# Turning x1 before its mean is known, and dividing exponentials ahead of their transposes, in a one-core perceiver layer

## The chip, the cores and the metric

The kernel runs on one core of a Trainium2 chip. The metric is the device time of one execution in microseconds, as the median of several executions; the same program is also executed once under the hardware profiler. TensorE (PE in the rows) multiplies and transposes, VectorE (DVE) and ScalarE (ACT) do the element-wise work, GpSimd (POOL) converts types, and SyncE (SP) issues nearly all transfers.

## The reference

Three sub-layers follow each other on 2 x 64 tokens of width 1024, each with a residual:

```python
x = x + xattn(layernorm(x), ctx)      # q(x) @ q(ctx): both fake-quantised to 8 bits, ctx is 2 x 1024 x 1024
x = x + attn(layernorm(x))            # Wq, Wk, Wv, rotary, causal softmax, Wo; 32 heads of 32, 8 KV heads
x = x + ffn(layernorm(x))             # int8 weights with scales, bias, rank-16 LoRA
```

In the attention, `scores = q k / sqrt(32)` with a causal mask, `attn = softmax(scores)`, `ctx = attn v`, `out = ctx @ Wo.T`. The division by the row sum of the exponentials may be done before or after the product with v; the layernorm before it is `(x - mean) / sqrt(var + eps)`, and its division may be put off to the rotary tables and to v, since q, k and v are linear in it. Its mean may not be put off, but it may be subtracted before or after the transpose.

## The kernel before, in words

All 128 tokens (2 batches of 64) stand on the 128 partitions. TensorE contracts over partitions, so each matrix product needs the activations transposed into 8 tiles of 128 x 128.

**Cross product.** `ctx` comes in 7 pieces of 1 MB and a last one in two halves (`LAST_PIECES`, 512 columns each). VectorE (`quantise`) rounds batch 0 and, for the last two pieces, ScalarE (`quantise_second`) batch 1; TensorE (`cross`) accumulates into banks 2 and 3. VectorE then makes `x1` in two halves, each with its row sum, and `centre` gives `mean` and, with ScalarE's `centre_last`, `nrm = x1 - mean`. `transpose_centred` turns `nrm` in three pieces (2, 2 and 4 tiles); ScalarE copies the first two to `nT`, VectorE the third. `keep_warm(WARM_1)` puts three matmuls whose result nobody reads between the cross product and the transposes.

**Attention.** Heads are split into two halves a = 0, 1, each of four groups r (score banks 2 to 5) and four query tiles i. TensorE's order is written out by hand: keys (`project` with `wk`), queries(0), transposed keys, all eight steps of the values with `wv`, transposed queries(0), then scores(0), with queries(1) spread between as cover. `open_scores(r)` writes the mask into a score bank by a matmul with the identity, 256 columns for each half of heads, so it stands twice in the order. `shift` takes the row maximum off (VectorE), `exponent` is ScalarE's, `transpose_exp` turns the raw exponentials, `take_pT` copies them, and `attend` multiplies with `v2`, which ScalarE fills with four copies of 64 rows. The row sums go their own way: `inverse_sums` (VectorE) adds up, inverts and widens them to `rinvX`, `transpose_inverse` (TensorE, 4 transposes) turns them, `take_inverse` (ScalarE) copies them to `ripS`, and `normalise` (VectorE) multiplies the attended values by them into `cT`.

**Output and feed-forward.** `output(a, j, k0, k1)` multiplies `cT` with `wo` in three column pieces; parts for a = 0 serve as cover during the second half of the attention. ScalarE (`sum_wo`) and VectorE (`row_sum`) sum rows of `wo`, which give the mean of the next layernorm. Then come `transpose_x2` and `product`, the feed-forward in a high and a low part.

SP issues all loads in one order ahead of time: x, ctx, tables, `wk`, `wq` 0, small ones, `wq` 1, `wv`, `wq` 2, `wq` 3, then, once `ctx` is quantised, `wo`, `qwT`, bias and scales, each 1 MB but the last two.

Of the kernel before, what the change touches and what calls it, by code (L numbers as in the profile page):

```python
# [13 lines left out]
P = 128  # L14
B, T, E = 2, 64, 1024
# [16 lines left out]
WARM_A, WARM_B, WARM_0, WARM_1 = 9, 3, 2, 3  # L32
# [16 lines left out]
LAST_PIECES = [slice(0, HALF), slice(HALF, E)]  # L49
OUT_PIECES = [(0, HALF // 2), (HALF // 2, HALF), (HALF + HALF // 2, HALF // 2)]  # L50
# [17 lines left out]
def build(nc, x, ctx_in, ctx_last, params, consts, wk_in, wv_in, wq_in, wo_in, qwT, aT, bT, bias, scales, out):  # L68
    with ExitStack() as es:
# [40 lines left out]
        maskb = sb("maskb", [P, G, T], BF16)  # L110
# [3 lines left out]
        mean = sb("mean", [P, 3], F32)  # L114
        sqsum = sb("sqsum", [P, 3], F32)
# [10 lines left out]
        ripS = x0r[:, :].rearrange("p (a i t) -> p a i t", a=A, i=G)  # L126
        rinvX = sb("rinvX", [P, A, HALF], F32)
# [26 lines left out]
        qT = turned[:, 0:E].rearrange("p (k t) -> p k t", k=KT)  # L154
        cT = turned[:, E:2 * E].rearrange("p (k t) -> p k t", k=KT)
# [9 lines left out]
        XT = [None, [bank[0], bank[6], bank[1]], [bank[2], bank[3], bank[4]]]  # L165
# [6 lines left out]
        PTP = [bank[2], bank[4]]  # L172
        CTP, RIP = [[bank[0], bank[1]], [bank[3], bank[5]]], [bank[6], bank[7]]
        WOP = [bank[0], bank[1], bank[6]]
# [40 lines left out]
        s_cen = sem("centred")  # L215
        s_cena = sem("last_piece_centred")
        s_nt = sem("norm_transposed")
        s_nTa = sem("nT_first_half_ready")
        s_nTb = sem("nT_second_half_ready")
# [21 lines left out]
        s_rX = sem("rinvX_ready")  # L241
        s_rt = sem("rinv_transposed")
        s_rip = sem("rinv_transposed_copied")
        s_cT = sem("cT_ready")
# [19 lines left out]
        def ctx_words(b, k, cols):  # L264

            width = cols.stop - cols.start
            at0 = unit(b, k) * E + cols.start if k < KT - 1 else unit(0, k) * E + B * cols.start + b * width
            return raw[:, at0:at0 + width]
# [20 lines left out]
        def _(sp):  # L289
# [11 lines left out]
            for c in range(4):  # L301
# [10 lines left out]
            sp.wait_ge(s_u8a, 1 + len(LAST_PIECES))  # L312
# [12 lines left out]
        def _(act):  # L325
# [8 lines left out]
            def squares(i):  # L334

                if i == 1:
                    act.wait_ge(s_cen, 2)
                    act.wait_ge(s_cena, 1)
                else:
                    act.wait_ge(s_x2, len(WO_PIECES))  # L340
                nc.scalar.activation(sq_out, nrm[:, :], ACT.Square, accum_out=sqsum[:, i:i + 1]).then_inc(s_sq, 1)

            def centre_last(i, src):

                act.wait_ge(s_mean, i)
                nc.scalar.activation(nrm[:, HALF:E], src[:, HALF:E], ACT.Identity,
                                     bias=mean[:, i:i + 1]).then_inc(s_cena, 1)
# [23 lines left out]
            nc.scalar.activation(maskb[:, :, :], cst[:, C_MASK:C_MASK + T].unsqueeze(1).to_broadcast([P, G, T]),  # L371
                                 ACT.Copy).then_inc(s_mb, 1)
# [19 lines left out]
            def take_pT(a, j):  # L392
                act.wait_ge(s_pt, 2 * a + j + 1)
                nc.scalar.activation(pT[:, a, 2 * j:2 * j + 2], PTP[j][:, :], ACT.Copy).then_inc(s_pT, 1)

            def take_inverse(a):
                act.wait_ge(s_rt, a + 1)
                nc.scalar.activation(ripS[:, a], RIP[a][:, :], ACT.Copy).then_inc(s_rip, 1)

            def sum_wo(k):  # L400
                act.wait_ge(s_wo[k // 2], 16)
                if k >= 3:
                    act.wait_ge(s_ws, k - 2)
                nc.scalar.activation(unused[k % 2], wo[:, k, :], ACT.Copy,
# [3 lines left out]
            act.wait_ge(s_v, 1)  # L408
            act.wait_ge(s_nw, 8)
            for b in range(B):  # L410
                toks = slice(b * T, (b + 1) * T)
                for x in range(2):
                    nc.scalar.activation(v2[x * T:(x + 1) * T, b, :], VP[toks, 0:2 * P], ACT.Copy,
                                         scale=rs[toks, 1, 4:5]).then_inc(s_v2, 1)
            sum_wo(0)
            exponent(0, 0)
            exponent(0, 1)
            take_pT(0, 0)
            take_pT(0, 1)
            take_inverse(0)  # L420
            for k in (2, 3, 4):
                sum_wo(k)
            take_queries(1)
            sum_wo(5)
            exponent(1, 0)
            exponent(1, 1)
            take_pT(1, 0)
            take_pT(1, 1)
            take_inverse(1)
# [43 lines left out]
        def _(dve):  # L473
# [17 lines left out]
            def centre(i, src, pieces):  # L491

                total = psum[:, i, 0:1]
                dve.wait_ge(s_x1, pieces)
                nc.vector.tensor_scalar(mean[:, i:i + 1], total, psum[:, i, pieces - 1:pieces], -1.0 / E,
                                        ALU.add, ALU.mult).then_inc(s_mean, 1)
                dve.wait_ge(s_mean, i)
# [560 lines left out]
```

## Time and profile before

| | us |
|---|---|
| median of 3 runs (87.77 to 87.85) | 87.80 |
| the profiled execution, its own time | 87.89 |
| its span in the trace | 86.1 |
| TensorE busy | 74.3 |
| VectorE busy | 54.0 |
| ScalarE busy | 32.1 |
| GpSimd busy | 23.2 |

The profiled execution took 1.79 us more than its span; that part lies outside the records. In the timeline and chain rows the first number is the start in us from the span's start, the second the length in us, followed by the engine, the line of the kernel, and what was written from what; "x4" counts records. A product of f32 data leaves two records for each matmul (two passes), so "x16" are eight matmuls. What stands in square brackets is the idle time before a row, and who ended it.

### The profile page before, as it was taken

Reading aid. Unit: us, or ns where it says so; the run is one execution under the profiler, and the core shown is the slowest. Engines: PE = TensorE matmul, PEld = TensorE weight load, DVE = VectorE, ACT = ScalarE, POOL = GpSimd, SP = SyncE. Lnnn points to the kernel's source line nnn. Section 1 sums busy time; section 2 is a strip of 40 time slices with the busy share of each in tenths; the row PEclk is TensorE's granted clock in tenths of the full one; section 3 lists DMA queues with packets and bytes.
Section 4 is the critical chain, followed back from the end, with each engine's and each line's share of the span. In section 5 each row is a group of like instructions: output and inputs, shape, how many; then the busy total and the mean of one; then the engine's idle time right before and its main releaser. Section 6 shows DMA issues by size and latency. Waiting matters only on the chain.

```text
span 86.1 us, 1355 instructions
## 1 busy us (share of the span) xinstructions
PE 74.3 (86%) x534; PEld 44.5 (52%) x534; DVE 54.0 (63%) x113; ACT 32.1 (37%) x56; POOL 23.2 (27%) x17
## 2 busy tenths in 40 slices
PE   0029589997999899999999999999899999999950
PEld 0013053552344785446866555466478648786840
DVE  4488999987367556004406994898953428668670
ACT  2400441000571980001059749752649703460000
POOL 7990049900000006991000000079910000000000
PEclk9999999999999999999999999999999999999999
DMA  2999999999999999999999999930000000000122
GB/s 21 338 365 424 426 426 430 426 423 419 356 428 419 413 419 425 415 419 417 415 417 413 411 394 355 399 131 13 0 0 0 8 0 0 0 0 0 61 78 105
DMA packets 5878, 22.83 MB, mean 265 GB/s; under 512 B 624, under 2 KB 2288, under 8 KB 4208
## 3 DMA queue, kind: packets, MB, share of 16 engines
q1 hardware_dynamic: 5584, 22.68, 66.0%
q10 hardware_dynamic: 288, 0.07, 0.4%
q8 instruction: 4, 0.07, 0.3%
q14 instruction: 2, 0.02, 0.1%
HBM read 22.22 MB, written 0.52 MB: 264 GB/s over the span
## 4 chain that ended last, share of the span: by engine, by line
PE 63%; DMA 21%; DVE 6%; SPq 4%; ACT 2%; issue 1%; ACTq 0%
PE bank L795 25%; DMA raw<-ctx_dram 21%; PE bank L869 13%; PE bank L962 9%; PE bank L761 3%; SPq L294 3%; PE bank L822 2%; PE bank L833 2%; DVE ctxq L632 2%; DVE rmax L630 2%; ACT ctxq L362 1%; PE bank L846 1%; PE bank L789 1%; PE bank L811 1%; PE bank L854 1%
## 5 line engine op out<-in xcount | busy, mean ns | idle before, releaser
L869 PE MATMUL bank<-raw,turned 128*128 128x512 f32 (+2 forms) x48 | 15.3, 455 | 0.0
L795 PE MATMUL bank<-wq,nT 128*128 128x512 f32 x32 | 14.9, 599 | 0.0
L560 DVE TENSOR_SCALAR ctxq<-raw,sc,par 128x1024 uint8<-128x1024 f32 (+1 forms) x15 | 12.3, 870 | 3.0 <-DMA raw<-ctx_dram 1.8
L736 PE MATMUL bank<-warmb 128*128 128x512 bf16 x17 | 6.9, 555 | 5.9 <-DVE stats L526 5.9
L761 PE MATMUL bank<-ctxq,shift_parts 128*64 128x512 f16 x64 | 10.4, 406 | 0.9 <-DVE ctxq L560 0.6
L869 PEld LDWEIGHTS bank<-raw,turned 128*128 128x128 f32 x48 | 8.6, 190 | 4.6 <-issue 4.0
L795 PEld LDWEIGHTS bank<-wq,nT 128*128 128x128 f32 x32 | 5.7, 190 | 5.1 <-issue 5.0
L453 POOL TENSOR_SCALAR x0r<-xs,rowsum 128x1024 f32<-128x1024 f32 x1 | 5.1, 5125 | 5.5 <-DVE rowsum L573 5.5
L736 PEld LDWEIGHTS bank<-warmb 128*128 128x128 bf16 x17 | 1.9, 127 | 9.0 <-issue 8.9
L761 PEld LDWEIGHTS bank<-ctxq,shift_parts 128*64 128x64 f16 x64 | 3.5, 115 | 6.0 <-DVE ctxq L560 2.6
L362 ACT ACTIVATE ctxq<-raw,par,sc 128x512 uint8<-128x512 f32 (+1 forms) x3 | 2.9, 959 | 9.8 <-DMA raw<-ctx_dram 9.2
L761 PE MATMUL bank<-ctxq,q1T 128*64 128x512 f16 x32 | 6.4, 395 | 0.0
L469 POOL CAST qwa<-raw 128x2048 fp32r<-128x2048 int8 x3 | 5.6, 1898 | 0.0
L605 DVE TENSOR_TENSOR ctxq<-bank,rot_tab 128x512 f32<-128x512 f32 x2 | 1.4, 692 | 6.6 <-PE bank L795 6.6
L630 DVE TENSOR_REDUCE rmax<-bank 128x8 f32<-128x512 f32 x4 | 2.7, 687 | 4.2 <-PE bank L822 4.2
L455 POOL CAST bF<-bTs 128x1024 fp32r<-128x1024 f32 x1 | 1.0, 1037 | 15.9 <-DMA bTs<-bT_dram 15.9
L285 POOL MEMSET ctxq<- 128x2048 f32 x3 | 5.3, 1808 | 0.0
L962 PE MATMUL bank<-qwa,n_hi 128*128 128x288 f32 (+2 forms) x24 | 5.2, 332 | 0.0
L463 POOL CAST qwa<-aTs 128x128 fp32r<-128x128 f32 x1 | 0.3, 296 | 17.4 <-issue 17.4
L459 POOL TENSOR_TENSOR bF<-bTs,bF 32x1024 fp32r<-32x1024 f32 x2 | 4.8, 2398 | 0.2
L962 PE MATMUL bank<-qwa,n_lo 128*128 128x288 f32 (+2 forms) x24 | 4.6, 326 | 0.0
L962 PEld LDWEIGHTS bank<-qwa,n_hi 128*128 128x128 f32 x24 | 3.7, 191 | 0.5 <-issue 0.3
(116 smaller groups left out, 116.7 us busy)
## 6 DMA issues: line engine op xcount, KB each, us to landing
raw<-ctx_dram SPq DMA_DIRECT2D x7, 1024.0 KB, 12.2
wq<-wq_dram SPq DMA_DIRECT2D x4, 1024.0 KB, 22.2
raw<-wo_dram SPq DMA_DIRECT2D x4, 1024.0 KB, 21.8
raw<-ctx_last_dram SPq DMA_DIRECT2D x2, 512.0 KB, 19.3
wk<-wk_dram SPq DMA_DIRECT2D x1, 1024.0 KB, 22.7
wv<-wv_dram SPq DMA_DIRECT2D x1, 1024.0 KB, 21.1
raw<-qwT_dram SPq DMA_DIRECT2D x1, 1024.0 KB, 21.6
xs<-x_dram SPq DMA_DIRECT2D x1, 512.0 KB, 3.7
```

The source lines that it names most:

```text
L285: engine.memset(words, HALF_FILL).then_inc(s_fill[c], 1)
L362: nc.scalar.activation(ctx_bytes[:, u * E:(u + 1) * E, 0][:, cols], ctx_words(1, k, cols), ACT.Identity, scale=sc[:, 1:2], bias=par[:, Z2: ...
L453: nc.gpsimd.tensor_scalar(x0r[:, :], xs[:, :], rowsum[:, 1:2], 0.0, ALU.add, ALU.add).then_inc(s_x0r, 1)
L459: nc.gpsimd.tensor_tensor(bF[rows, :], bTs[rows, :], bF[rows, :], ALU.subtract).then_inc(s_bF, 1)
L469: nc.gpsimd.tensor_copy(*wide(piece)).then_inc(s_qwf, 1)
L560: nc.vector.tensor_scalar(to[:, cols], ctx_words(b, k, cols), sc[:, 1:2], par[:, Z2:Z2 + 1], ALU.mult, ALU.add).then_inc(s_u8, 1)
L630: nc.vector.tensor_reduce(top, s4, AX.X, ALU.max).then_inc(s_max, 1)
L736: nc.tensor.matmul(spare[:, 0:HALF], warmb[:, 0:P], warmb[:, :], start=True, stop=True)
L761: last = nc.tensor.matmul(XP[j][toks, 0:c1 - c0], lhsT(toks), ctxq[:, at0 + c0:at0 + c1], start=(k == 0 and n == 0), stop=(k == KT - 1 and ...
L795: last = nc.tensor.matmul(dst, nT[:, k, :], weight(k), start=(k == 0), stop=(k == KT - 1))
L869: last = nc.tensor.matmul(WOP[j][:, 0:n], cT[:, k, :], wo_row[:, k, row0:row0 + n], start=(k == 0), stop=(k == KT - 1))
L962: last = nc.tensor.matmul(FFP[j][:, 0:width], src[:, k, :], qwa[:, k, first:first + width], start=(n == 0 and k == 0), stop=(n == 1 and k ...
```

## The change

What it does, part by part:

- **Head.** `keep_warm(WARM_1)` is gone. ScalarE's rounding of the last `ctx` piece is cut from two steps of 512 columns to four of 256, and `cross` of that piece as well. `x1` is transposed as it is, the first four tiles as soon as its first half is there. The mean is written 128 columns wide (`mean_wide`), transposed too (`transpose_mean`), and VectorE adds it to the transposed tiles: `nT = x1T + mean^T`. ScalarE copies `x1T` out of its banks in two steps, and squares `x1` with the mean as a bias. The score banks are opened once, 512 columns wide, with a mask copy of 512 columns.
- **Probabilities.** `probabilities(a, j)` sums, inverts and multiplies the exponentials in place, ahead of `transpose_exp`, which now waits for it. `inverse_sums`, `transpose_inverse`, `take_inverse` and `normalise` are gone; `cT` is now a plain copy, by ScalarE for three of the four pieces, by VectorE for the last.
- **Order.** The values move from ahead of the scores to between and behind the exponentials' transposes; `wv` is loaded one place later. Scores(1) stand right behind `attend(0)`. `v2` is filled with one copy of 128 rows and two of 64. `row_sum` takes rows 3, 6 and 7, `sum_wo` 0, 1, 2, 4 and 5.
- **Tail.** The last two high-part matmuls of the second product piece stand ahead of the LoRA matmuls.

```diff
-WARM_A, WARM_B, WARM_0, WARM_1 = 9, 3, 2, 3
+WARM_A, WARM_B, WARM_0 = 9, 3, 2
...
-                if c == 1:
+                if c == 2:
                     sp.dma_start(wv[:, :, :], wv_in).then_inc(s_wv, 16)
...
-                quantise_second(KT - 1, cols)
+                for c0 in (cols.start, cols.start + QUARTER):
+                    quantise_second(KT - 1, slice(c0, c0 + QUARTER))
...
-            centre_last(1, x1)
-            for j, (k, n) in enumerate(PIECES[0:2]):
-                act.wait_ge(s_nt, j + 1)
-                nc.scalar.activation(nT[:, k:k + n, :], XT[1][j][:, 0:n * P], ACT.Copy).then_inc(s_nTa, 1)
+            for j, done in enumerate((1, 3)):
+                act.wait_ge(s_nt, done)
+                nc.scalar.activation(x1T[:, 4 * j:4 * j + 4, :], XT[1][j][:, :], ACT.Copy).then_inc(s_x1T, 1)
...
+            def take_attention(a, x):
+                act.wait_ge(s_c, a + 1)
+                nc.scalar.activation(cT[:, 4 * a + x:4 * a + 4:2, :],
+                                     CTP[a][x][:, 0:2 * P].rearrange("p (m t) -> p m t", m=2), ACT.Copy).then_inc(s_cT, 1)
+
+            def take_values():
+                act.wait_ge(s_v, 1)
+                act.wait_ge(s_nw, 8)
+                nc.scalar.activation(v2[:, 0, :], VP[:, 0:2 * P], ACT.Copy, scale=rs[:, 1, 4:5]).then_inc(s_v2, 1)
+                for x in range(2):
+                    toks = slice((1 - x) * T, (2 - x) * T)
+                    nc.scalar.activation(v2[x * T:(x + 1) * T, 1, :], VP[toks, 0:2 * P], ACT.Copy,
+                                         scale=rs[toks, 1, 4:5]).then_inc(s_v2, 1)
...
+            def turn_and_centre():
+
+                dve.wait_ge(s_x1, len(LAST_PIECES))
+                nc.vector.tensor_scalar(mean_wide[:, :], psum[:, 1, 0:1].to_broadcast([P, P]), psum[:, 1, 1:2], -1.0 / E,
                                         ALU.add, ALU.mult).then_inc(s_mean, 1)
+                dve.wait_ge(s_nt, 2)
+                for j, (k, n) in enumerate(PIECES):
+                    dve.wait_ge(s_x1T, 1 if j < 2 else 2)
+                    nc.vector.tensor_tensor(nT[:, k:k + n, :], x1T[:, k:k + n, :],
+                                            MTP[:, 0:P].unsqueeze(1).to_broadcast([P, n, P]), ALU.add).then_inc(s_nT, 1)
...
+            def probabilities(a, j):
+
+                n = 2 * a + j + 1
+                dve.wait_ge(s_exp, n)
+                nc.vector.tensor_reduce(rsum[:, a, 2 * j:2 * j + 2], eS[:, a, 2 * j:2 * j + 2], AX.X,
+                                        ALU.add).then_inc(s_sum, 1)
+                dve.wait_ge(s_sum, n)
+                nc.vector.reciprocal(rinv[:, a, 2 * j:2 * j + 2], rsum[:, a, 2 * j:2 * j + 2]).then_inc(s_inv, 1)
+                dve.wait_ge(s_inv, n)
+                e4 = eS[:, a, 2 * j:2 * j + 2]
+                nc.vector.tensor_tensor(e4, e4, rinv[:, a, 2 * j:2 * j + 2].unsqueeze(3).to_broadcast([P, 2, G, T]),
+                                        ALU.mult).then_inc(s_p, 1)
...
             def transpose_exp(a, j):
 
-                pe.wait_ge(s_exp, 2 * a + j + 1)
+                pe.wait_ge(s_p, 2 * a + j + 1)
...
-            product(0, n_hi, 1, 2, 6)
+            product(0, n_hi, 1, 2, KT)
```

TensorE from the end of the cross product to the keys, before. `warmb` is the operand of the kept-warm matmuls, `maskb` with `identb` opens a score bank, `cst` with `nrm` (or `x`, `mean_wide`) is a transpose:

```order
L761 MATMUL bank<-ctxq,q1T 64x512 x2
L736 MATMUL bank<-warmb 128x512 x3
L800 MATMUL bank<-maskb,identb 128x256 x4
L789 MATMUL bank<-cst,nrm 128x128 x8
L795 MATMUL bank<-wk,nT 128x256 x8
```

The same place after the change:

```order
L762 MATMUL bank<-ctxq,q1T 64x256 x2
L788 MATMUL bank<-cst,x 128x128 x4
L804 MATMUL bank<-maskb,identb 128x512 x3
L795 MATMUL bank<-cst,mean_wide 128x128
L788 MATMUL bank<-cst,x 128x128 x4
L804 MATMUL bank<-maskb,identb 128x512
L799 MATMUL bank<-wk,nT 128x256 x8
```

The warm matmuls are gone, half of the transposes stand ahead of the mean, and one more transpose, the mean's, stands ahead of the other half.

TensorE from the values to the last of queries(1), before. `cst` with `ctxq` is the transpose of queries (L811) or exponentials (L833), `kT` with `turned` the scores, `cst` with `rinvX` the transposed inverse sums, `ctxq` with `v` is `attend`:

```order
L795 MATMUL bank<-wv,nT 128x256 x8
L811 MATMUL bank<-cst,ctxq 128x128 x4
L795 MATMUL bank<-wq,nT 128x512
L822 MATMUL bank<-kT,turned 64x64 x32
L795 MATMUL bank<-wq,nT 128x512 x3
L833 MATMUL bank<-cst,ctxq 128x128 x4
L795 MATMUL bank<-wq,nT 128x512
L833 MATMUL bank<-cst,ctxq 128x128 x4
L795 MATMUL bank<-wq,nT 128x512
L854 MATMUL bank<-cst,rinvX 128x128 x4
L846 MATMUL bank<-ctxq,v 32x2x64 x16
L795 MATMUL bank<-wq,nT 128x512 x2
```

After the change, from scores(0) (L830) to scores(1) (L830 again); L841 turns the exponentials, L819 the queries, L854 is `attend`:

```order
L830 MATMUL bank<-kT,turned 64x64 x32
L799 MATMUL bank<-wq,nT 128x512 x2
L799 MATMUL bank<-wv,nT 128x256 x2
L799 MATMUL bank<-wq,nT 128x512 x3
L799 MATMUL bank<-wv,nT 128x256
L841 MATMUL bank<-cst,ctxq 128x128 x4
L799 MATMUL bank<-wv,nT 128x256
L841 MATMUL bank<-cst,ctxq 128x128 x4
L799 MATMUL bank<-wv,nT 128x256 x2
L819 MATMUL bank<-cst,ctxq 128x128 x4
L854 MATMUL bank<-ctxq,v 32x2x64 x16
L830 MATMUL bank<-kT,turned 64x64 x32
```

All of queries(1) now stands ahead of the exponentials' transposes, the values end two matmuls behind them, and nothing stands between the values' end and scores(1) but transposed queries and `attend`.

ScalarE in the same stretch, before, from the copied queries (L385) through the four copies of the values (L413), a sum of `wo` rows (L404), two exponentials, two copies of turned exponentials and the copy of the inverse sums:

```order
L385 ACTIVATE turned<-bank 128x512
L413 ACTIVATE v<-bank,rs 64x256 x4
L404 ACTIVATE q,raw<-raw 128x1024
L389 ACTIVATE ctxq<-ctxq 128x512 x2
L394 ACTIVATE ctxq<-bank 128x512 x2
L398 ACTIVATE x0r<-bank 128x512
```

And after:

```order
L383 ACTIVATE turned<-bank 128x512
L387 ACTIVATE ctxq<-ctxq 128x512
L412 ACTIVATE q,raw<-raw 128x1024
L387 ACTIVATE ctxq<-ctxq 128x512
L412 ACTIVATE q1T,raw<-raw 128x1024
L392 ACTIVATE ctxq<-bank 128x512 x2
L402 ACTIVATE v<-bank,rs 128x256
L405 ACTIVATE v<-bank,rs 64x256 x2
L383 ACTIVATE turned<-bank 128x512
L396 ACTIVATE turned<-bank 128x2x128 x2
```

The copies of the values now stand behind everything of the first half, and the second half's queries are copied behind them.

## Rows read from the trace of the kernel before

**Rows 1.** The page: TensorE's granted clock in 40 slices, 9 is full.

```profile
PEclk9999999999999999999999999999999999999999
```

**Rows 2.** The chain that ended last, in order of time: start, length, what.

```profile
51.20 0.44 PE bank L854 x4
...
56.97 0.44 PE bank L800 x4
...
65.06 6.23 PE bank L869 x20
...
78.00 0.09 issue
```

**Rows 3.** Timeline from 25 to 30 us, all engines.

```profile
25.02 0.82 ACT L362 ACTIVATE ctxq<-raw,par,sc 128x512 uint8<-128x512 f32 x1 [0.52 <-DMA raw<-ctx_last_dram]
...
25.98 0.62 PE L761 MATMUL bank<-ctxq,shift_parts 128*64 128x512 f16 x4
...
26.75 0.82 PE L736 MATMUL bank<-warmb 128*128 128x512 bf16 x3
26.85 0.75 DVE L586 SCALAR_TENSOR_TENSOR x<-bank,sc,x0r 128x512 f32<-128x512 f32 x1 [0.51 <-PE bank L761]
...
27.65 0.21 DVE L495 TENSOR_SCALAR mean<-psum 128x1 f32<-128x1 f32 x1
...
28.78 0.66 ACT L376 ACTIVATE nT<-bank 128x256 f32<-128x256 f32 x2 [0.16 <-PE bank L789]
...
29.31 3.69 PE L795 MATMUL bank<-wk,nT 128*128 128x256 f32 x16
```

**Rows 4.** The page's DMA issues: count, size, us from issue to landing.

```profile
wk<-wk_dram SPq DMA_DIRECT2D x1, 1024.0 KB, 22.7
wv<-wv_dram SPq DMA_DIRECT2D x1, 1024.0 KB, 21.1
```

**Rows 5.** Timeline of SP's issues.

```profile
6.25 1.97 SPq L299 DMA_DIRECT2D wk<-wk_dram  x1
...
16.87 0.44 SPq L309 DMA_DIRECT2D wv<-wv_dram  x1
```

**Rows 6.** Timeline from 43 to 57 us, the first half of the attention.

```profile
43.38 0.60 PE L811 MATMUL bank<-cst,ctxq 128*128 128x128 f32 x4
...
44.01 0.60 ACT L385 ACTIVATE turned<-bank 128x512 f32<-128x512 f32 x1 [3.51 <-PE bank L811]
44.51 1.94 ACT L413 ACTIVATE v<-bank,rs 64x256 f32<-64x256 f32 x4
...
44.77 1.06 PE L822 MATMUL bank<-kT,turned 32*64 32x64 f32 x64
...
45.87 0.69 DVE L630 TENSOR_REDUCE rmax<-bank 128x8 f32<-128x512 f32 x1 [3.88 <-PE bank L822]
...
47.92 0.69 DVE L632 TENSOR_TENSOR ctxq<-bank,rmax 128x512 f32<-128x512 f32 x1
...
51.56 0.67 PE L846 MATMUL bank<-ctxq,v 64*32 64x128 f32 x32
...
52.37 0.76 DVE L651 TENSOR_TENSOR turned<-bank,x0r 128x256 f32<-128x256 f32 x2 [0.50 <-PE bank L846]
...
54.18 0.69 DVE L605 TENSOR_TENSOR ctxq<-bank,rot_tab 128x512 f32<-128x512 f32 x1 [1.06 <-PE bank L795]
...
55.57 0.69 DVE L612 TENSOR_TENSOR ctxq<-ctxq 128x512 f32<-128x512 f32 x1
```

**Rows 7.** Groups of instructions by form: busy us, mean ns of one, idle before.

```profile
L362 ACT ACTIVATE ctxq<-raw,par,sc 128x512 uint8<-128x512 f32 x2 | 1.6, 817 | 0.5 <-DMA raw<-ctx_last_dram 0.5
...
L362 ACT ACTIVATE ctxq<-raw,par,sc 128x1024 uint8<-128x1024 f32 x1 | 1.2, 1244 | 9.2 <-DMA raw<-ctx_dram 9.2
...
L641 DVE RECIPROCAL rinv<-rsum 128x16 f32<-128x16 f32 x2 | 0.5, 253 | 0.1
```

**Rows 8.** Timeline of VectorE in the tail, the second piece's scaling.

```profile
81.14 0.75 DVE L703 SCALAR_TENSOR_TENSOR ctxq<-bank,rs,raw 128x512 f32<-128x512 f32 x1 [0.73 <-PE bank L962]
```

More of the change, by code:

```diff
@@ L114, in build @@
         mean = sb("mean", [P, 3], F32)
+        mean_wide = sb("mean_wide", [P, P], F32)
+        mean1 = mean_wide[:, 0:1]
         sqsum = sb("sqsum", [P, 3], F32)
@@ L409, in _ @@
[L409 to L415, printed above, removed]
             exponent(0, 0)
+            sum_wo(0, 0)
             exponent(0, 1)
+            sum_wo(1, 1)
             take_pT(0, 0)
             take_pT(0, 1)
-            take_inverse(0)
@@ L760, in cross @@
                         at0 = unit(b, k) * E
-                        last = nc.tensor.matmul(XP[j][toks, 0:c1 - c0], lhsT(toks), ctxq[:, at0 + c0:at0 + c1],
-                                                start=(k == 0 and n == 0), stop=(k == KT - 1 and n == 2))
-                if k == KT - 1:
-                    last.then_inc(s_xp, 1)
+                        last = nc.tensor.matmul(XP[j][toks, at:at + c1 - c0], lhsT(toks), ctxq[:, at0 + c0:at0 + c1],
+                                                start=(k == 0 and n == 0),
+                                                stop=(k == KT - 1 and n == 2 and c1 == LAST_PIECES[j].stop))
+                return last
             for k in range(KT - 2):
                 pe.wait_ge(s_u8, B * (k + 1))
-                for j in range(len(LAST_PIECES)):
-                    cross(k, j)
+                for j, cols in enumerate(LAST_PIECES):
+                    cross(k, j, cols.start, cols.stop)
             keep_warm(WARM_0, bank[6])
@@ L821, in scores @@
                                 rows, toks = slice(r * DH, (r + 1) * DH), slice(b * T, (b + 1) * T)
-                                last = nc.tensor.matmul(SCO[r][toks, i * T:(i + 1) * T], qT[rows, 4 * a + i, toks],
+                                last = nc.tensor.matmul(SCO[r][toks, (G * a + i) * T:(G * a + i + 1) * T], qT[rows, 4 * a + i, toks],
                                                         kT[rows, a, toks], start=False, stop=True,
@@ L845, in attend @@
                             dst = CTP[a][x][r * DH:(r + 1) * DH, 0:2 * P].rearrange("p (m t) -> p m t", m=2)
-                            last = nc.tensor.matmul(dst[:, :, toks], v2[rows, b, heads], pT[rows, a, r, :, toks],
+                            last = nc.tensor.matmul(dst[:, :, toks], v2[rows, x ^ b, heads], pT[rows, a, r, :, toks],
                                                     start=(b == 0), stop=True, skip_group_check=True)
                 last.then_inc(s_c, 1)
-            def transpose_inverse(a):
-                pe.wait_ge(s_rX, a + 1)
-                for i in range(G):
-                    last = nc.tensor.transpose(RIP[a][:, i * P:(i + 1) * P], rinvX[:, a, i * P:(i + 1) * P], ident)
-                last.then_inc(s_rt, 1)
             def output(a, j, k0, k1):
@@ L914, in _ @@
             scores(0)
-            queries(1, 1, 4)
-            transpose_exp(0, 0)
+            queries(1, 3, 4)
             pe.wait_ge(s_wq[3], 16)
             queries(1, 4, 5)
+            values(2, 4)
+            queries(1, 5, KT).then_inc(s_q, 1)
+            values(4, 5)
+            transpose_exp(0, 0)
+            values(5, 6)
             transpose_exp(0, 1)
-            queries(1, 5, 6)
-            transpose_inverse(0)
-            pe.wait_ge(s_v2, 2 * B)
+            values(6, KT).then_inc(s_v, 1)
+            pe.wait_ge(s_rk, 3)
+            transpose_queries(1)
+            pe.wait_ge(s_v2, 3)
             attend(0)
-            queries(1, 6, KT).then_inc(s_q, 1)
+            pe.wait_ge(s_qT, 2)
+            scores(1)
             pe.wait_ge(s_cT, 2)
```

214 lines of the change are left out of this document (92 added, 122 removed).

## The prediction

> **What bounds the kernel now.** I read the page first, then the chain of waits, then the timeline of the stretches the diff touches. The page gives TensorE 74.3 of 86.1 us busy, and from the keys on it is more than that: the keys start at 29.31 [rows 3], and from there to the last feed-forward matmul at 83 us the chain stays on TensorE but for hand-overs. So a matmul taken out there is worth its own length, if the engine doesn't wait instead. The window I account for runs from the keys' start, 29.31, to the first `output(1, 0)` matmul. That one lies within the row of 20 records that starts at 65.06 in the chain [rows 2]; its timeline start is 64.99, and one hand-over of 0.10 and two matmuls of 0.43 lie ahead, so it starts at 65.95. Ahead of the keys the bound is the last `ctx` transfer and then a relay of engines: VectorE's x1 at 26.85, mean at 27.65, transposes, copies at 28.78 [rows 3].
>
> **Unit costs.** The keys' 8 matmuls of 256 columns stand 0.43 apart (3.69 for all, with the last one's drain) [rows 3]; 512 columns of f32 cost 0.86. Four transposes cost 0.44, four openings of 256 columns 0.44 [rows 2]. Scores cost 0.99 on TensorE (44.77 to the next product) and `attend` 0.60 (51.56 to 52.16) [rows 6].
>
> **Part 1, the head.** *Quarter steps.* ScalarE takes 0.817 for 512 columns and 1.244 for 1024, so a column costs 0.83 ns and an instruction 0.39 [rows 7]; 256 columns take 0.60 (worked out from these two). The two steps that end the piece then take 0.60 + 0.60 + 0.02 = 1.23 instead of 0.82, from 25.02 on. The matmuls of the first quarter (0.32) run inside it; those of the last start at 26.25 + 0.14 = 26.39 (the lag that stands between 25.84 and 25.98 now [rows 3]) and end at 26.71, where the whole step now ends at 25.98 + 0.64 = 26.62. So I charge +0.09. If ScalarE overlapped the two by 0.10, as its two short copies do that take 0.66 together [rows 3], it would be 0.00. I take no overlap because four copies with a per-row scale, as these have, take 1.94 for four of 0.47 [rows 6]. The Trainium skill ("ScalarE: Activation LUTs", the section on what a table load costs) says that back-to-back activations overlap by about 93 ns; by it the charge would be near 0, and the copies of the values below 0.2 shorter. The row with the scales shows no such overlap. The skill's "VectorE: DVE Perf Modes" (section on the TRN2 errata) advises tiles of 512 elements or more because the fixed part is paid for each instruction, which speaks against this edit, as the row does.
>
> *Mean and transposes.* The second half of x1 then ends at 27.70 and `mean_wide` at about 28.03: 128 columns instead of one, between 0.21 (the row for one column [rows 3]) and 0.35; I take 0.29. The warm matmuls (26.75) go and their place is taken by four transposes (0.44) and three openings (0.64), done by 27.8, ahead of the mean. One transpose and its drain take some 0.4, VectorE's first sum of 256 columns 0.42, so the keys' operand is ready at 28.9; ScalarE has copied the first `x1T` tiles by then. Later tiles: the last sum needs `x1T` 2 (about 29.4) and ends near 30.1; the keys want it at 30.7.
>
> *What is late next.* The keys also need `wk`. It is issued at 6.25 [rows 5] and lands 22.7 later [rows 4], at 28.95. No edit moves this transfer. So the keys start at 29.0 whatever the relay gains: **-0.31**, between -0.36 and 0.
>
> *Opening the banks once*: 4 x 256 columns leave TensorE's order behind the keys: **-0.44** [rows 2]; the extra 256 columns ahead of the keys stand where TensorE waits for the mean.
>
> **Part 2, the two transposed inverse sums**: 2 x 0.44 gone [rows 2], **-0.88**. So work shrinks by 1.32, and what decides is how much the new waits give back.
>
> **Part 3, the order up to scores(1).** Until the queries' transposes nothing waits: `wq` 2 takes the slot of `wv`, which is issued at 16.87 and lands 21.1 later, at 38.0 [rows 4, 5], before it is used at 39.6; the values, one slot later, are wanted at 42.6. TensorE: keys' transposes 39.39 (now 39.70, less 0.31), + 0.22, three of queries(1) 2.57, transposes 0.44, two of the values 0.86 = 43.48, and 0.09 of hand-over as now: scores(0) at 43.57. Then 0.99, five of queries(1) 4.29, six of the values 2.57 and two sets of transposes 0.88 give 52.30, if the transposes of the exponentials don't wait.
>
> They don't. VectorE starts 1.10 behind the scores and needs 2.74 for both shifts (45.87 to 48.61) [rows 6], so to 47.41. `probabilities` is a sum of 0.69, an inversion of at most 0.25 [rows 7] and a product of 0.69 (the nearest row is the SBUF sum at 55.57 [rows 6]), with gaps 1.69: ready at 49.10 and 50.79. TensorE reaches them at about 50.1 and 51.0.
>
> Behind them stands rotate(2), 2.08 long (54.18 to 56.26 [rows 6]), done at 52.87: **TensorE waits 0.57** there, then needs 0.44. But ScalarE is later still. It can copy the values only at 52.30 + 0.22 = 52.52. Three copies at 0.485 (four take 1.94 [rows 6]) take 1.46, to 53.98. `attend(0)` then starts at 54.05 (a **second wait, 0.68**) and ends at 54.65; ScalarE copies the queries by 54.6 and, with the 0.16 that stands between such a copy and the scores now (44.61 to 44.77 [rows 6]), scores(1) start at 54.77. So at this place 1.25 of waits plus 0.12 replace what the cover did.
>
> **Part 4, from scores(1) to `output(1, 0)`.** Scores 0.99 to 55.76. ScalarE's two copies of the attended values start 0.81 behind `attend` (52.37 against 51.56 now [rows 6]) and end at 55.5, just hidden. Output: 4 x 0.86 + 3 x 0.43 = 4.72, and 0.10 of hand-over, to 60.58. VectorE: 55.87 + 2.74 + 0.03 + 1.69 = 60.33, hidden by 0.2. Transposes 0.44, two outputs 0.86, to 61.88; the second probabilities are ready at 60.33 + 1.66 = 62.0, so after a wait of 0.15 the transposes (0.44) start at 62.05. Two outputs 0.86 and a hand-over 0.1 put `attend(1)` at 63.46; 0.60, 0.1 and one output of 0.43 lead to 64.6. The copies of `cT` start 0.81 behind `attend(1)` again and take 0.39 (one of 256 columns, half of 0.66 and the overlap), so they are ready at 64.66, and `output(1, 0)` starts at 64.75: a third small wait. Against 65.95 this is **-1.20**.
>
> **Tail.** Everything behind is TensorE-bound and relative. The two moved matmuls fill the 0.09 ahead of the LoRA matmuls [rows 2]: **-0.09**; VectorE's `add_lora` comes 0.34 later, which its 0.73 of idle time ahead of the next piece at 81.14 [rows 8] takes up; without it the 0.34 would come on top.
>
> **Sum.** Span 86.1 - 1.20 - 0.09 = 84.8; own time 87.89 - 1.29 = 86.6; the median stands 0.09 below the profiled execution, so **86.5 us**. By parts: -0.31 start, -1.32 work, +0.34 net of new waits over old ones.
>
> **Rivals.**
> 1. *The waits at 52 to 55 us are larger.* The chain from the last values matmul to scores(1) is ScalarE's alone: each 0.1 more in the copies, or a product with a broadcast operand at twice its 0.69 (four of them, of which the ones ahead of rotate(2) and of the second half's last transposes count, 0.7 to 1.4), comes straight onto the path. Against it: no VectorE row of this width on two operands is over 0.69. Time 87.0 to 87.5. Chance 0.17.
> 2. *The waits are smaller:* ScalarE overlaps its copies, the drains are shorter, rotate(2) hides. 0.4 to 0.6 less: 86.0. Chance 0.14.
> 3. *TensorE's clock falls*, the case on the other side. The granted clock is full in all slices [rows 1], and nothing in the stretch from 26.7 to 29.0 is then a long matmul but the openings; at 52.3 to 55.8 there are two waits with only transposes, `attend` and scores around them. If the clock went from 2.4 to 1.2 GHz in either, each us of work costs another: for 2 to 4 us, 88.5 to 90.5. It decides as soon as the new gaps (0.6 and 0.7) are enough; against it, it holds the full clock now through stretches of transposes, `attend` and scores as well, and each gap is under 1 us. Chance 0.06.
> 4. *The gain is lost elsewhere* (a transfer or GpSimd at a fixed time): 87.6 to 87.9. Nothing in the chain behind 66 us waits for one now. Chance 0.03.
>
> My forecast, 86.2 to 86.9, has 0.60.
>
> **How the numbers follow.** Rivals 1 and 2 are inside the range, 3 and 4 outside: 85.9 to 87.4. A measurement tells about 0.2% from no change, that is 87.6 and below for faster. Faster 0.90 (forecast, rival 2, nearly all of rival 1), within 0.2% 0.03, slower 0.07.
>
> **What would show it.** The keys should start at 29.0 with `wk`'s landing as the releaser, not `nT`; if they start earlier, `wk`'s landing was read wrongly. Ahead of `attend(0)` there should be two idle gaps on TensorE, for VectorE's rotation and for ScalarE's `v2`, 1.25 together; scores(1) should start at 54.8 on ScalarE's copy. `output(1, 0)` should start near 64.75. Wrong would be: transposes of exponentials that wait at 50 us, a product in `probabilities` over 0.8, or a clock below full in any slice.

## The result, and the profile after

The changed kernel took 87.35 us (87.27 to 87.45, 4 runs) against 87.81 (87.77 to 87.85), a ratio of 0.9950 with the interval 0.9936 to 0.9963. So it is 0.46 us faster, where 1.3 were forecast. The profiled execution took 87.30 with a span of 85.5, against 87.89 and 86.1.

The keys started as forecast. In the timeline around 28 us (start, length, engine, line, what; idle time and its releaser in brackets), the mean is written 128 wide in 0.29, turned at 27.82, added at 28.18, and the keys wait for `wk`:

```profile
24.97 1.09 ACT L360 ACTIVATE ctxq<-raw,par,sc 128x256 uint8<-128x256 f32 x2 [0.22 <-DMA raw<-ctx_last_dram]
...
26.68 0.75 DVE L590 SCALAR_TENSOR_TENSOR x<-bank,sc,x0r 128x512 f32<-128x512 f32 x1 [0.48 <-PE bank L762]
...
27.47 0.29 DVE L498 TENSOR_SCALAR mean_wide<-psum 128x128 f32<-128x128 f32 x1
...
28.18 0.75 DVE L503 TENSOR_TENSOR nT<-turned,bank 128x256 f32<-128x256 f32 x2 [0.42 <-PE bank L795]
...
29.04 3.72 PE L799 MATMUL bank<-wk,nT 128*128 128x256 f32 x16 [0.46 <-DMA wk<-wk_dram]
```

These answer to [rows 3]. The two quarters took 1.09 in all and x1's second half started at 26.68 instead of 26.85: a gain, not the charge of 0.09. (0.05 of the 0.17 is the last `ctx` piece, whose rounding started at 24.97 instead of 25.02.)

The first half of the attention came out as forecast in sum, but with the two waits shared out otherwise (timeline of the same kernel, 52 to 56 us, against [rows 6]):

```profile
52.64 0.42 PEld L819 LDWEIGHTS bank<-cst,ctxq 128*128 128x128 f32 x4 [0.37 <-DVE ctxq L614]
...
52.71 0.47 ACT L402 ACTIVATE v<-bank,rs 128x256 f32<-128x256 f32 x1 [0.27 <-PE bank L799]
...
53.21 0.96 ACT L405 ACTIVATE v<-bank,rs 64x256 f32<-64x256 f32 x2
...
54.23 0.67 PE L854 MATMUL bank<-ctxq,v 64*32 64x128 f32 x32 [0.92 <-ACT v L405]
...
54.85 1.06 PE L830 MATMUL bank<-kT,turned 32*64 32x64 f32 x64
```

Scores(1) start at 54.85, forecast 54.77. The queries' transposes start at 52.65 instead of 52.87: VectorE's rotation is done at 52.59 (51.90 + 0.69), so TensorE hardly waits for it, and the bracket of 0.37 is that of the weight loads (PEld), which overlap the matmuls. The wait for `v2` is longer instead, 0.92 against 0.68, and `attend(0)` starts at 54.23 instead of 54.05. ScalarE's copies decide in both accounts.

The second half is where it parts. The same timeline from 56 to 63 us:

```profile
56.23 6.02 POOL L473 CAST qwa<-raw 128x2048 fp32r<-128x2048 int8 x3 [2.68 <-DMA raw<-qwT_dram]
...
59.55 0.95 DVE L647 TENSOR_TENSOR ctxq<-ctxq,rinv 128x512 f32<-128x512 f32 x1
...
61.37 1.43 DVE L647 TENSOR_TENSOR ctxq<-ctxq,rinv 128x512 f32<-128x512 f32 x1
...
62.85 0.66 PE L841 MATMUL bank<-cst,ctxq 128*128 128x128 f32 x4 [0.71 <-DVE ctxq L647]
```

VectorE's product of exponentials and inverse sums took 0.69 twice in the first half and 0.95 and 1.43 in the second, and TensorE waited 0.71 for the last one; the four transposes behind that wait then took 0.66 on the chain, against 0.44 where nothing is waited for. GpSimd's three casts of the int8 weights ran across both. The chain that ended last puts `output(1, 0)` at 65.61 (forecast 64.75, before 65.95), and shows what it passed through:

```profile
59.55 0.95 DVE ctxq L647
...
61.37 1.44 DVE ctxq L647
62.80 0.04 issue
62.85 0.66 PE bank L841 x4
63.51 0.87 PE bank L872 x4
64.37 0.60 PE bank L854 x32
64.97 0.63 PE bank L872 x2
65.60 0.00 issue
65.61 5.41 PE bank L872 x16
...
76.81 1.39 PE bank L962 x6
78.19 0.47 PE bank L987 x2
78.67 3.75 PE bank L962 x24
```

In the tail the LoRA pair costs 0.47 on the chain instead of 0.09 + 0.71; from the transpose ahead of it to the last matmul (76.58 to 82.42, before 76.84 to 82.98) 0.30 was gained, where 0.09 was forecast.

### The profile page after: what moved, and what is told of

Read it like the earlier page. It is cut to its first block, busy times and chain, and to the rows that moved or that the text cites. A ratio compares the mean times of both kernels' runs of the same rounds, so it can differ in the third digit from the quotient of the medians.

```text
span 85.5 us, 1351 instructions
## 1 busy us (share of the span) xinstructions
PE 70.7 (83%) x530; PEld 43.0 (50%) x532; DVE 56.2 (66%) x114; ACT 32.1 (38%) x57; POOL 23.6 (28%) x17
## 4 chain that ended last, share of the span: by engine, by line
PE 53%; DMA 26%; DVE 9%; SPq 6%; ACT 2%; issue 1%
DMA wk<-wk_dram 26%; PE bank L799 25%; PE bank L872 10%; PE bank L962 9%; SPq L296 4%; DVE ctxq L647 3%; PE bank L830 2%; PE bank L841 2%; DVE ctxq L634 2%; DVE rmax L632 2%; PE bank L854 1%; DVE rsum L641 1%; ACT v L405 1%; PE bank L882 1%; SPq L299 1%
## 5 line engine op out<-in xcount | busy, mean ns | idle before, releaser
L762 PE MATMUL bank<-ctxq,shift_parts 128*64 128x512 f16 (+1 forms) x72 | 9.9, 360 | 2.3 <-DVE ctxq L564 1.6
L737 PE MATMUL bank<-warmb 128*128 128x512 bf16 x13 | 5.2, 552 | 6.0 <-DVE stats L530 5.9
L360 ACT ACTIVATE ctxq<-raw,par,sc 128x256 uint8<-128x256 f32 (+1 forms) x5 | 3.4, 726 | 9.8 <-DMA raw<-ctx_dram 9.6
L762 PE MATMUL bank<-ctxq,q1T 128*64 128x512 f16 (+1 forms) x36 | 6.5, 355 | 0.0
L799 PE MATMUL bank<-wv,nT 128*128 128x256 f32 x16 | 4.3, 380 | 0.0
L799 PE MATMUL bank<-wk,nT 128*128 128x256 f32 x16 | 3.7, 386 | 0.5 <-DMA wk<-wk_dram 0.5
## 6 DMA issues: line engine op xcount, KB each, us to landing
raw<-wo_dram SPq DMA_DIRECT2D x4, 1024.0 KB, 21.6
raw<-qwT_dram SPq DMA_DIRECT2D x1, 1024.0 KB, 21.6
```

What stands on the lines that cost most here:

```text
L737: nc.tensor.matmul(spare[:, 0:HALF], warmb[:, 0:P], warmb[:, :], start=True, stop=True)
L762: last = nc.tensor.matmul(XP[j][toks, at:at + c1 - c0], lhsT(toks), ctxq[:, at0 + c0:at0 + c1], start=(k == 0 and n == 0), stop=(k == KT - ...
L799: last = nc.tensor.matmul(dst, nT[:, k, :], weight(k), start=(k == 0), stop=(k == KT - 1))
```

## The experiments

Theory A: GpSimd's casts hold up the product, which reads two operands from SBUF (the on-chip memory that holds every tile but the banks). Rival B: ScalarE's sums of `wo` rows, of which one also runs there, or the second half itself. Two more came up on the way: C, that the wait ahead of scores(1) is ScalarE's copies of the values and on the path; and D, that the parts don't add because the changed kernel's attention ends at a time fixed by the landing of the int8 weights.

### GpSimd's casts held back behind all products

```diff
             pool.wait_ge(s_qw, 16)
+            pool.wait_ge(s_p, 4)
             for piece in WIDEN[:3]:
```

> The changed kernel with GpSimd's three widening casts held back until all four products of probabilities are done. Theory A (the casts hold up VectorE's product, which reads two SBUF operands): both late products take 0.69 instead of 0.95 and 1.43, so the second set of exponentials is turned about 0.9 earlier (62.85 becomes 62.0), output(1, 0) starts near 64.8 instead of 65.6, and the time falls by about 0.8 us, from 87.35 to 86.55. Rival B (ScalarE's long sums of wo rows or the operand's form slow the product): products stay at 0.95 and 1.43, the time stays at 87.35. If the casts, now from 62 to 67.6, collide with VectorE's later work or are late for the feed-forward, the gain is smaller than 0.8.

Measured: 86.17 us (86.07 to 86.33), ratio to the kernel before 0.981 (0.9796 to 0.9825). That is 1.2 below the changed kernel, more than the 0.8 expected. The timeline shows both late products at 0.69 and the casts behind them:

```profile
59.35 0.69 DVE L648 TENSOR_TENSOR ctxq<-ctxq,rinv 128x512 f32<-128x512 f32 x1
...
60.91 0.69 DVE L648 TENSOR_TENSOR ctxq<-ctxq,rinv 128x512 f32<-128x512 f32 x1
...
61.73 1.89 POOL L474 CAST qwa<-raw 128x2048 fp32r<-128x2048 int8 x1 [8.38 <-DVE ctxq L648]
...
66.73 1.11 DVE L675 TENSOR_SCALAR x1c<-x,mean 128x1024 f32<-128x1024 f32 x1
```

The timeline of this kernel has the second transposes at 61.77 (1.08 earlier than in the changed kernel), and its chain has `output(1, 0)` at 64.47; 0.27 of the gain is the earlier start of the keys (28.77). Theory A holds. The casts, now from 61.73 to 67.30, held up nothing on the chain, but they did hold up one more VectorE instruction, the last row: `x1c`, the one before the next layernorm, took 1.11 here and in the six other runs with the casts held behind four products (1.10 to 1.11), and 0.75 or 0.76 in the seven where they were over by then. It ended at 67.84, 0.54 behind the last cast, and it has a single tensor operand of 1024 columns.

### ScalarE's sums taken out instead

```diff
-            sum_wo(3, 4)
+            short_sum(4)
             exponent(1, 1)
-            sum_wo(4, 5)
+            short_sum(5)
```

> The changed kernel with ScalarE's sums of wo rows 4 and 5 replaced by a copy of one element each, so the mean of the last layernorm is not the reference's. GpSimd's casts stay where they are. Theory A (casts): the two late products still take about 0.95 and 1.43 and the second transposes still start at 62.8. Rival B (ScalarE's sums, of which one runs during each late product): they fall to 0.69.

Measured: 87.17 us in one run. The products are as slow without the sums:

```profile
59.21 1.17 DVE L651 TENSOR_TENSOR ctxq<-ctxq,rinv 128x512 f32<-128x512 f32 x1
...
61.25 1.43 DVE L651 TENSOR_TENSOR ctxq<-ctxq,rinv 128x512 f32<-128x512 f32 x1
...
62.73 0.66 PE L845 MATMUL bank<-cst,ctxq 128*128 128x128 f32 x4 [0.77 <-DVE ctxq L651]
```

Rival B falls for the sums. The part of it that names the second half itself is answered further down. The first product was even longer (1.17), because it was ready earlier against the same cast.

### Casts held back behind three products

```diff
             pool.wait_ge(s_qw, 16)
+            pool.wait_ge(s_p, 3)
             for piece in WIDEN[:3]:
```

> The changed kernel with the casts held back until the third of four products is done. Theory A in its lock form (whoever starts first keeps the other out for its whole instruction): the third product takes 0.69 and ends near 60.25, the first cast starts there and lasts 1.89 to 62.15, and the fourth product, issued near 61.1, ends 0.53 behind the cast, near 62.7, with a length near 1.6. If instead both engines share a port at half speed each, the fourth product takes at most 1.4 and the cast grows. Time near 87.2.

Measured: 87.08 us in one run. Timeline:

```profile
59.34 0.69 DVE L648 TENSOR_TENSOR ctxq<-ctxq,rinv 128x512 f32<-128x512 f32 x1
...
60.16 6.03 POOL L474 CAST qwa<-raw 128x2048 fp32r<-128x2048 int8 x3 [6.82 <-DVE ctxq L648]
...
60.89 1.70 DVE L648 TENSOR_TENSOR ctxq<-ctxq,rinv 128x512 f32<-128x512 f32 x1
```

The fourth product, issued 0.73 into the first cast, ends at 62.59: the cast's end by its undisturbed length (60.16 + 1.89 = 62.05) and 0.54 more. At half speed beside the cast it would have taken at most 1.4; with 1.70 it waits for the cast to end. The same sum fits the changed kernel: its last cast ends at 56.23 + 6.02 = 62.25, its last product at 62.80, 0.55 later. And the casts wait in turn: undisturbed ones have 1.89 each and the three of the kernel before 5.58 in all (from 57.16 on), here and in the changed kernel 6.0. What reads one operand of 512 columns from SBUF kept its length beside the casts: in the changed kernel the sums of the exponentials took 0.67 and the shifts of the scores, whose other operand is in a bank, 0.69.

The Trainium skill says this in "SBUF — State Buffer" (the section on the two separate sides, and the one on who interferes with whom): VectorE and GpSimd share one pair of ports as an exclusive lock, taken for a whole instruction, and a VectorE instruction with two SBUF inputs is locked out by a GpSimd instruction that reads SBUF. The traces agree: 0.69 becomes up to 1.70, and no product that was held up ended later than 0.55 behind the cast. This is the rule that spoke against the change, and my prediction did not weigh it.

### The casts cut into twelve short ones, at the old place

```diff
-            for piece in WIDEN[:3]:
-                nc.gpsimd.tensor_copy(*wide(piece)).then_inc(s_qwf, 1)
+            for h, ks in WIDEN[:3]:
+                for k in range(ks.start, ks.stop):
+                    last = nc.gpsimd.tensor_copy(*wide((h, slice(k, k + 1))))
+                last.then_inc(s_qwf, 1)
```

> The changed kernel with each of GpSimd's three casts of 2048 columns cut into four of 512 (about 0.57 each by the fixed part of small GpSimd rows), at the old place. Lock form of theory A: a product waits for one short cast at most, so the two late products take 0.7 to 1.2 each, together 0.3 to 0.9 less than now, and the time is 86.7 to 87.1. If bandwidth were shared, the cut would change nothing: 87.35.

Measured: 86.18 us (86.09 to 86.28), ratio 0.9806 (0.9790 to 0.9823), as good as holding them back and better than expected. A product now waits for one short cast at most:

```profile
56.25 7.67 POOL L474 CAST qwa<-raw 128x512 fp32r<-128x512 int8 x12 [3.00 <-DMA raw<-qwT_dram]
```

```profile
59.25 0.95 DVE L649 TENSOR_TENSOR ctxq<-ctxq,rinv 128x512 f32<-128x512 f32 x1
...
61.07 0.71 DVE L649 TENSOR_TENSOR ctxq<-ctxq,rinv 128x512 f32<-128x512 f32 x1
```

GpSimd pays for it with 7.67 instead of 6.02, which nothing waits for. The short casts move the same data in the same way, so a shared bandwidth would have left the last product near 1.43; it took 0.71.

### Other GpSimd work beside the first half's products: reads and writes, and writes alone

```diff
+            pool.wait_ge(s_sub, 2)
+            for idle in (x0r, xs):
+                nc.gpsimd.tensor_copy(idle[:, :], bTs[:, :])
             pool.wait_ge(s_rk, 3)
```

> The changed kernel with held casts, and two idle copies of 1024 f32 columns on GpSimd (read and write) from the second shift of the scores, 47.3 us, on, so during the first half's two products, which took 0.69 each in every run so far. Lock form of theory A: the first product (issued near 48.1) waits for the first copy's end near 48.4 and is about 0.9 to 1.0 long; the second copy starts when the product lets it, and the second product, issued near 49.6, is 0.8 to 1.0 long. Rival (something special to the second half, such as its banks or the int8 operand): both stay at 0.69. Transposes have 0.8 to 1.2 in hand here, so the time is 86.2 to 86.5.

Measured: 86.07 us in one run, a little below the 86.2 expected. The first product grew, and the second copy with it:

```profile
47.38 1.04 POOL L467 COPY x0r<-bTs 128x1024 f32<-128x1024 f32 x1 [8.48 <-DVE ctxq L638]
...
48.10 0.86 DVE L651 TENSOR_TENSOR ctxq<-ctxq,rinv 128x512 f32<-128x512 f32 x1
48.36 1.50 POOL L467 COPY xs<-bTs 128x1024 f32<-128x1024 f32 x1
...
49.83 0.69 DVE L651 TENSOR_TENSOR ctxq<-ctxq,rinv 128x512 f32<-128x512 f32 x1
```

The copy ended at 48.42, the product 0.54 behind it; the second copy took 1.50 instead of 1.04. The second product escaped, which I had not expected: the stretched copy ended at 49.86, just as the product was issued. So the effect is not tied to the second half or to int8. All traces say the same at another place, at which the code is the same in every kernel. The last step of the keys' rotation adds two SBUF operands of 256 columns, and GpSimd makes an f32 cast near it. In the changed kernel:

```profile
33.07 1.04 POOL L459 CAST bF<-bTs 128x1024 fp32r<-128x1024 f32 x1 [16.00 <-DMA bTs<-bT_dram]
...
33.72 0.66 DVE L614 TENSOR_TENSOR kr<-kr,ctxq 128x256 f32<-128x256 f32 x1
```

The same instruction took 0.43 in the kernel before and in one other run, where it started less than 0.2 before that cast's end, and 0.60 to 1.15 in the twelve others (this one among them), where it started earlier; there it ended 0.27 or 0.28 behind the cast. Nothing on the path waits for it, so it cost nothing.

With two fills in place of the copies (`memset` for `tensor_copy`):

> The same kernel with two fills (write only) of the same size in place of the two copies. If what the engines share is the way by which the second SBUF operand is read, the two first products stay at 0.69; if a write is enough, they grow as with copies.

Measured: 86.03 us in one run, and no effect at all beside a fill of 0.95:

```profile
47.31 0.95 POOL L467 MEMSET x0r<- 128x1024 f32 x1 [8.41 <-DVE ctxq L638]
...
48.05 0.69 DVE L651 TENSOR_TENSOR ctxq<-ctxq,rinv 128x512 f32<-128x512 f32 x1
```

So a write alone is not enough; what they share is a way of reading. That rests on one product beside a fill.

### The head alone, and everything but the head

The kernel before with the new head alone:

```diff
-                pe.wait_ge(s_u8a, 2 + j)
-                cross(KT - 1, j)
+                for q in range(2):
+                    pe.wait_ge(s_u8a, 2 + 2 * j + q)
+                    c0 = cols.start + q * QUARTER
+                    last = cross(KT - 1, j, c0, c0 + QUARTER)
...
-            centre(1, x1, 2)
+            turn_and_centre()
```

> The kernel before with the head of the change alone: no warm matmuls, quarter steps, x1 turned uncentred, the mean turned and added; score banks still opened twice and 256 wide, attention and tail as before. Theory A (the relay ahead of the keys is what the head shortens, and wk's landing holds it back only in some executions: in the four runs since, it landed 1.3 us earlier and the keys started at 28.72 to 28.85): keys near 28.8 instead of 29.31, the time lower by 0.4 to 0.55. Rival (wk's landing binds as in the two first profiles): keys at 29.0, the time lower by 0.3. If the gain is taken back by a wait in the attention, nearly 0.

Measured: 87.39 us against 87.82, ratio 0.9941 (0.9928 to 0.9955): 0.43 faster. Keys at 28.86; `wk` landed at 6.33 + 21.4 = 27.7, so the transfer did not bind. And the changed kernel with the old head:

```diff
-            turn_and_centre()
+            centre(1, x1, 2)
+            dve.wait_ge(s_nt, 3)
+            nc.vector.tensor_copy(nT[:, 4:8, :], XT[1][2][:, :].rearrange("p (k t) -> p k t", k=4)).then_inc(s_nTb, 1)
```

> The changed kernel with the old head (warm matmuls, whole steps, x1 centred before its transposes), everything else as in the changed kernel, score banks opened once 512 wide, casts where they were. If the parts add up: the head alone gave 0.43 and the whole change 0.46 to 0.47, so attention, order and tail alone gave nearly nothing, 87.75 to 87.85, although they take 1.3 us of work off TensorE. If the head shifts the products against the casts, it can be 0.2 either way.

Measured: 87.22 us against 87.78, ratio 0.9940 (0.9926 to 0.9954). I had expected no gain at all. The head alone is worth 0.43, the rest alone 0.56, and both together 0.46. The timeline shows why they don't add:

```profile
56.11 6.02 POOL L479 CAST qwa<-raw 128x2048 fp32r<-128x2048 int8 x3 [2.48 <-DMA raw<-qwT_dram]
...
61.24 1.43 DVE L656 TENSOR_TENSOR ctxq<-ctxq,rinv 128x512 f32<-128x512 f32 x1
...
62.73 0.66 PE L847 MATMUL bank<-cst,ctxq 128*128 128x128 f32 x4 [0.53 <-DVE ctxq L656]
```

The second transposes start at 62.73 here, 62.85 in the changed kernel, 62.73 without the sums and 62.65 with three products ahead of the casts. They stand behind the last cast's end (or, held, the first one's), and the casts start when `qwT` lands, at 56.2 (34.60 + 21.6). In the first three the keys started at 29.13, 29.04 and 28.72, but the transposes stand 6.62 behind the start of the casts in all three. Whatever is gained ahead of them is given back there. The decisive run has the old head and the casts held back:

> The changed kernel with the old head and GpSimd's casts held back until all four products are done. Theory D (in the changed kernel the last product ends 0.53 behind the last cast, whose time is set by the landing of the int8 weights near 56.2, so nothing ahead of it counts): with the casts out of the way the head counts again. Keys start at 29.1 here against 28.77 with the new head and held casts, so output(1, 0) starts near 64.8 instead of 64.47 and the time is 0.3 to 0.4 above 86.17, near 86.5, while with the casts in place the old head cost nothing (87.22 against 87.35). Rival (the new head brings nothing behind an attention in this order, whatever the casts do): 86.1 to 86.2.

Measured: 86.66 us against 87.89, ratio 0.9857 (0.9835 to 0.9880). By the ratios the head is worth 0.4 us here (0.9857 against 0.9810), after it was worth nothing with the casts in place. The profiled execution shows more than that, because its last `ctx` piece was also late (its last rounding at 25.22 against 24.97), so the keys started at 29.52 and `output(1, 0)` at 65.13. Between the two lie 35.6, as with the new head and held casts (64.47 - 28.77 = 35.7) and 1.0 less than with the casts in place (65.61 - 29.04 = 36.6). Theory D, that the landing of the int8 weights pins the end of the changed kernel's attention, holds. No run moved the landing itself.

### Smaller terms

`wk` in two transfers, on the kernel with held casts:

```diff
-            sp.dma_start(wk[:, :, :], wk_in).then_inc(s_wk, 16)
+            for c in range(2):
+                sp.dma_start(wk[:, 4 * c:4 * c + 4, :], wk_in[:, 4 * c:4 * c + 4, :]).then_inc(s_wk[c], 16)
```

> The changed kernel with GpSimd's casts held back until all products are done, and wk loaded as two transfers of half the size with a semaphore each, so that the first four key matmuls need only the first. Against the kernel with held casts (86.17): if wk's landing binds in most executions, 0.3 faster; if it binds only now and then, 0 to 0.1 faster in the median, and the keys start at 28.7 to 28.8 on VectorE's sum.

Measured: 86.15 us (86.00 to 86.22), ratio 0.9806 (0.9793 to 0.9820): the same as unsplit. Keys at 28.65 on VectorE's sum. `wk` landed at 29.0 in the profiles of the kernel before and of the changed one, and at 27.5 to 27.8 in the eleven others that leave it whole, so it binds in some executions only. The two late ones were also taken first, and whether the difference lies between executions or between the chips they ran on is not shown.

Whole steps instead of quarters for the last piece, on the kernel with held casts:

```diff
-                for c0 in (cols.start, cols.start + QUARTER):
-                    quantise_second(KT - 1, slice(c0, c0 + QUARTER))
+                quantise_second(KT - 1, cols)
```

> The changed kernel with held casts, and ScalarE's last ctx piece rounded in two steps of 512 columns again, the cross product of that piece too. By my prediction's sum the quarters cost 0.09, so the second half of x1 would start 0.1 earlier here; by the trace of the changed kernel, where two quarters took 1.09 together and x1's second half started at 26.68 instead of 26.85, it starts 0.15 to 0.2 later here, and the keys with it.

Measured: 86.27 us in one run. x1's second half started at 26.92, and the keys at 28.99. But its `ctx` piece also landed 0.12 later (25.09 against 24.97 in the changed kernel), so of the 0.24 against 26.68 half is the piece; from the piece's first rounding to x1 it is 1.83 against 1.71. Quarters gain 0.12.

The values' copies shared by two engines, on the kernel with held casts; VectorE's two copies stand behind its rotation, and row 6 is summed later:

```diff
+            dve.wait_ge(s_v, 1)
+            for n, rows in enumerate((slice(0, T), slice(T, P))):
+                nc.vector.tensor_scalar(v2[rows, n, :], VP[0:T, 0:2 * P], rs[0:T, 1, 4:5], None,
+                                        ALU.mult).then_inc(s_v2d, 1)
             row_sum(3)
-            row_sum(6)
```

> The changed kernel with held casts, and the copies of the values shared: VectorE copies tokens 0 to 63 (two copies of 64 rows) behind its rotation, ScalarE tokens 64 to 127 (two instead of three copies); VectorE's sum of wo row 6 goes behind the last product of probabilities. Theory C (ScalarE's three copies are the chain from the last values matmul to attend(0) and scores(1)): attend(0) starts 0.5 earlier, scores(1) 0.45 earlier, and the time falls by 0.4 from 86.17 to 85.75. Rival (VectorE's chain to the second half's last product sets the end and is no shorter): 86.1 to 86.2.

Measured: **85.66 us** (85.49 to 85.81), ratio 0.9752 (0.9737 to 0.9767), which beats both kernels: 2.2 us below the one before. Scores(1) start at 54.19, right behind `attend(0)`:

```profile
52.50 0.96 ACT L404 ACTIVATE v<-bank,rs 64x256 f32<-64x256 f32 x2 [0.27 <-PE bank L803]
52.50 0.98 DVE L663 TENSOR_SCALAR v<-bank,rs 64x256 f32<-64x256 f32 x2
...
53.59 0.67 PE L858 MATMUL bank<-ctxq,v 64*32 64x128 f32 x32 [0.49 <-ACT v L404]
54.19 1.06 PE L834 MATMUL bank<-kT,turned 32*64 32x64 f32 x64
```

Theory C holds: that wait was ScalarE's, and it was on the path once the lock was not. The chain of this kernel passes ScalarE's two copies and then stays on TensorE to 80.81, so the later sum of row 6 has no part in the gain.

## Why the prediction was wrong

- **What bounds the kernel**: right where nothing else is in the way. With the casts held back, 35.70 lay between the keys' start and `output(1, 0)` (28.77 to 64.47), where the sum had 35.75.
- **The head**: the keys started at 29.04 on `wk` as forecast, but the relay ahead of them was 0.3 faster than its sum (the first operand ready at about 28.6, 0.43 behind 28.18, against 28.9), which `wk` hid. One trace was also taken for all: in eleven later ones `wk` landed some 1.3 earlier, and then the head is worth more, 0.43 in time. The quarters were mis-sized by sign: +0.09 charged, 0.12 gained, since the two overlap by 0.10 (1.09 for two of 0.60). I had taken the copies of the values as the nearer row, and the two short copies of [rows 3] were the right one. The Trainium skill's overlap of about 93 ns ("ScalarE: Activation LUTs", the section on what a table load costs) fits the quarters; it doesn't fit the three copies of the values, which stand 0.50 apart at 0.47 each.
- **The order up to scores(1)**: right in sum, scores(1) at 54.85 against 54.77, and in what decides, ScalarE's copies. The 1.25 of waits was shared out wrongly: nearly all of it was for `v2`, and next to none for VectorE's rotation, which was done 0.28 sooner than its sum.
- **From scores(1) to `output(1, 0)`**: the step that failed. The product was sized 0.69 from the sum at 55.57 [rows 6], with "no VectorE row of this width on two operands is over 0.69" to back it. (The rows of 0.75 in [rows 3] and [rows 8], which take two tensors and a scalar, are over it.) That row was right for the engine alone; it ended at 56.26, just ahead of the casts, which began at 57.16 in the kernel before. VectorE's instructions beside those casts have at most one large operand in SBUF, so nothing in the kernel before showed the lock in that stretch. The term measured 0.95 and 1.43, the wait ahead of the second transposes 0.71 instead of 0.15, the transposes 0.66 instead of 0.44, and `output(1, 0)` came 0.86 late. With the lock out of the way it came at 64.47, and the time was 86.17, 0.33 better than my 86.5.
- **Rivals**: number 1 had a doubled product and put it at 87.0 to 87.5, where the time fell, but looked for the cause in the operand's form, and the same product took 0.69 with the casts out of the way; that the time lies there is luck. Number 4, a gain lost at a fixed time, I dismissed because nothing in the old chain waits for one. The change itself made such a time count: a new instruction of VectorE came to stand beside GpSimd's old ones. The clock did not fall.
- **Tail**: 0.30 instead of 0.09. The matmuls moved ahead of the LoRA pair gave the 0.09 of waiting, and the pair itself cost 0.24 less on the chain. Four transposes are also 0.22 longer behind a wait (0.66 against 0.44), and the pair no longer waits; that this is the same thing was not tried.

## What to carry to other kernels

When a change puts a VectorE instruction with two SBUF operands on the path, look at what GpSimd reads in those microseconds, not only at VectorE's own rows: beside a long cast a product of 0.69 ends 0.54 behind that cast, early or late as it may start beside it. One large operand can be enough, as `x1c` shows, though the row sums of 1024 columns kept their length of 1.21. The cure is cheap, a wait on the engine that has time, or short casts instead of long ones. And when two parts of a change don't add up, look for an instruction that ends at a fixed time behind both.

## What the runs showed of the hardware

- A product of 0.69 with two operands in SBUF waits for a reading GpSimd instruction that started first, up to a length of 1.70, and ends 0.54 to 0.55 behind it; the part of 0.15 that is missing overlaps. One of 0.43 ended 0.27 or 0.28 behind an f32 cast, in twelve traces. GpSimd waits for VectorE in the same way (a copy of 1.04 took 1.50). A product beside a fill on GpSimd kept its 0.69.
- A `tensor_scalar` of 1024 f32 columns from SBUF to SBUF, with one tensor operand, is held too: 1.10 to 1.11 instead of 0.75, ending 0.54 behind the cast.
- The same transfer, issued at 6.2 to 6.7 us in the same place of the queue, landed at 29.0 in two profiles and at 27.5 to 27.8 in eleven others, so that one profile can't tell whether it binds.
